# A two-layer block with linear attention, ALiBi attention and eight experts: first operands fetched by chunks, position rows made once, and the work around the score loop rearranged

## The diff under test

- **First operands by chunks.** `QV`, `QR` and `QP` move out of `OPS`'s memory, and the heads 0 and 1 are loaded chunk by chunk (`first_load`, 14 DMAs a chunk), between the stores of the projection. The order in which a pair takes the query chunks goes from 0, 3, 1, 2 to 0, 1, 2, 3.
- **Position rows once.** ACT makes those of eight heads at a time (96 rows, four instructions) during the first layer, SP stores them to a DRAM tensor `position_rows`, and one DMA a head brings them back. POOL's `rows` and ACT's `first_of` go. The position table that POOL's queue loads at the start has 96 rows in place of 12. `prepare`, which splits the slopes, moves from the projection to the first layer.
- **Routing.** The ranks are worked out by chunks in five larger steps (`rank`), three of four during the projection; the rest (`sort`) is laid into the first steps of the loop, two in each.
- **Expert biases.** The matmuls and copies that laid them into the accumulator (`turn_routing`, `output_biases`) go. Each block's bias is fetched with it, and DVE adds it as it copies the block out (`expert_out`, on ACT before).
- **Banks.** The two halves of an expert block share bank 5, the second nine steps after the first (it was four), and a-tiles have three banks.
- **Row maxima.** `rows_out` is issued from ACT's queue. A pair's loads are split: the second head's come eight steps after the first's, with a block's fetch between.
- **Steps.** The first block is at step 92 (84), its `down` at 18 steps (14); gathers are 3, 5 and 8 tiles at a time (6, 5, 5).

The DMAs that set `x_rows` to zero stand where they stood.

```diff
-ORDER = (0, 3, 1, 2)
+ORDER = (0, 1, 2, 3)
-FIRST_BLOCK, EVERY = 84, 20
+FIRST_BLOCK, EVERY = 92, 20
-DOWN_AT = {n + 14: b for n, b in BLOCK_AT.items()}
+DOWN_AT = {n + 18: b for n, b in BLOCK_AT.items()}
...
+            def first_load(c):
+
+                cols = slice(CH * c, CH * c + CH)
+                sp.wait_ge(parts_out[0], 16 * c + 16)
+                sp.wait_ge(parts_out[2], 16 * c + 16)
+                for h in range(2):
+                    sp.dma_start(OPS[0:POS, h, :, cols], all_rows[0, POS * h:POS * h + POS, :, cols]).then_inc(first_in[c], 16)
...
+            for c in range(NC):
...
+                if c:
+                    first_load(c - 1)
+            first_load(NC - 1)
...
-                p, rest = divmod(n - LEAD - 2, PER_PAIR)
+                p, rest = divmod(n - LEAD - 1, PER_PAIR)
                 if rest == 0 and 1 <= p < PAIRS - 1:
                     sp.wait_ge(b_scored, PER_PAIR * p)
                     load(2 * p + 2)
+                if rest == 8 and 1 <= p < PAIRS - 1:
                     load(2 * p + 3)
...
+            def position_rows(eight):
+
+                act.wait_ge(scl, 6)
+                act.wait_ge(cast_in, 32)
+                for side in range(2):
+                    wait(act, rows_kept[side], 16 * eight)
+                    act.activation(PROWS[side], POSR[:, side, :], ACT.Copy, scale=SCL[:, side, eight:eight + 1])\
+                        .then_inc(rows_made, 1)
...
+            def rows_out(m):
+
+                p, a = m // NC, ORDER[m % NC]
+                act.wait_ge(mt_copied, m + 1)
+                for j in range(2):
+                    act.dma_start(OPS[ROWS_A:ROWS_B, (2 * p + j) % 4, 0, CH * a:CH * a + CH].rearrange(
+                        "j (q t) -> j q t", q=TC), MT[3 * TC * j:3 * TC * j + 3 * TC, m % 2, :]).then_inc(mrow[m % NC], 16)
...
+            def expert_out(b):
...
+                dve.scalar_tensor_tensor(YB[:, b % 2, :].rearrange("p (q d) -> p q d", d=D),
+                                         B2B[:, b % 2:b % 2 + 1, :].broadcast_to([P, 2, D]), 2 * WS ** 2,
+                                         PS[7][:, :].rearrange("p (q d) -> p q d", d=D), ALU.mult, ALU.add).then_inc(ye_copied, 1)
...
                 else:
-                    pe.wait_ge(a_reduced, tile - 1)
-                bank = PS[tile % 4] if tile < WIDE else PS[tile % 2]
+                    pe.wait_ge(a_reduced, tile - 2)
+                if tile == WIDE:
+                    pe.wait_ge(sorting, SORTED)
+                bank = PS[tile % 4] if tile < WIDE else PS[(0, 1, 6)[tile % 3]]
```

More of the change, by code:

```diff
@@ L387, in _ @@
                              ONEB[0:3, :].unsqueeze(1).broadcast_to([3, NC, CH])).then_inc(ones_in, 16)
+            for m in range(4):
+                sp.wait_ge(parts_out[m], 16 * NC)
             load(2)
@@ L1021, in prepare @@
                                                  ALU.mult, ALU.add).then_inc(scl, 1)
-                dve.tensor_scalar(B1S[:, :, 0, :], B1[:, :, 0, :], WS, None, ALU.mult).then_inc(scl, 1)
-                dve.tensor_scalar(B1S[:, :, 2, :], B1[:, :, 0, :], 0.851, None, ALU.mult).then_inc(scl, 1)
-                dve.tensor_scalar(B1S[:, :, 1, :], B1[:, :, 1, :], 1.0, WS, ALU.add, ALU.mult).then_inc(b1_prep, 1)
+            front(0, True)
+            for c in range(NC):
+                if c + 1 < NC:
+                    front(c + 1, c + 2 < NC)
+                if c == NC - 1:
+                    gated(c - 1)
+                    norm_apply(0, NC)
+                back(c)
+                gate(c)
+                if c:
+                    next_stats(c - 1)
@@ new lines, in rank @@
+            def rank(c, k):
+                tiles = slice(TC * c, TC * c + TC)
+                own = LG[:, tiles, :].unsqueeze(3).broadcast_to([P, TC, E, E])
+                other = LG[:, tiles, :].unsqueeze(2).broadcast_to([P, TC, E, E])
+                lower = TAB[:, E * NT + 32:].rearrange("p (e f) -> p e f", e=E).unsqueeze(1).broadcast_to([P, TC, E, E])
+                if c == 0 and k == 0:
+                    dve.wait_ge(table_in, 16)
+                if k == 0:
+                    dve.wait_ge(lg_copied, TC * c + TC)
+                wait(dve, ranked, 5 * c + k)
+                if k == 0:
+                    ins = dve.tensor_tensor(RIVAL, other, own, ALU.is_gt)
+                elif k == 1:
+                    ins = dve.tensor_tensor(EQUAL, other, own, ALU.is_equal)
+                elif k == 2:
+                    ins = dve.tensor_tensor(EQUAL, EQUAL, lower, ALU.mult)
+                elif k == 3:
+                    ins = dve.tensor_tensor(RIVAL, RIVAL, EQUAL, ALU.add)
+                else:
+                    ins = dve.tensor_reduce(RANK[:, tiles, :], RIVAL, AX.X, ALU.add)
+                ins.then_inc(ranked, 1)
@@ L1512, in _ @@
             pe.wait_ge(cast_in, 32)
-            side_work = [(turn_routing, c) for c in range(NC)] + [(output_biases, r) for r in range(NT // 2)]
             for n in range(STEPS):
@@ L1586, in _shape_constants @@
     first = np.arange(E * NT) % NT == 0
[L1587 removed]
+    table = np.concatenate([np.where(first, 0.0, 1.0), SLOTS * np.arange(8), np.arange(24),
+                            np.tri(E, E, -1).ravel()])
     table = np.broadcast_to(table, (P, len(table))).astype(np.float32)
+    pos_rows, pick = np.tile(pos_rows, (H // 2, 1, 1)), np.tile(pick, (H // 2, 1, 1))
     return table, pos_rows.astype(np.float32), pick, masks.astype(np.float32), np.eye(P, dtype=np.float32), sel
```

469 lines of the change are left out of this document (204 added, 265 removed).

## The computation

```python
qkv = xn @ qkv_w.T + qkv_b                      # 16 heads of 16 features
scores = einsum('bqhd,bkhd->bhqk', q, k) * scale
scores = where(causal, scores + slope[h] * (k_pos - q_pos), NEG)
s = (softmax(scores) @ v) @ out_w.T + out_b
top_vals, top_idx = top_k(xn @ gate_w.T + gate_b, 2)      # of 8 experts
routing = softmax(top_vals)
for e in range(8):                              # 256 -> 512 -> 256
    h = xn @ w1[e].T + b1[e]
    y = h_glu * sigmoid(1.702 * h_glu) * (h_lin + 1)
    g += (y @ w2[e].T + b2[e]) * weight_of(e)
x = x + s * silu(g)
```

## Where the time went without the edit

| | before |
|---|---|
| median of 3 runs | 970.29 us (963.93 to 971.34) |
| the profiled execution | 966.41 us, its span 964.6 us |
| PE busy | 794.3 us (82%) |
| DVE busy | 635.0 us (66%) |
| ACT busy | 499.3 us (52%) |
| POOL busy | 315.6 us (33%) |
| mean granted TensorE clock | 0.927 |

### One profiled run, no edit

How to read it: one execution, slowest core, us unless ns; L and a number is a source line. 1 busy time by engine, 2 the same in 40 slices (tenths; PEclk the granted TensorE clock), 3 DMA queues, 4 the chain that set the end, 5 groups by cost and what they waited for, 6 DMA issues and landing times.

```text
span 964.6 us, 13782 instructions
## 1 busy us (share of the span) xinstructions
PE 794.3 (82%) x4909; PEld 387.3 (40%) x4910; DVE 635.0 (66%) x1197; ACT 499.3 (52%) x1030; POOL 315.6 (33%) x363
## 2 busy tenths in 40 slices
PE   4474669933889999999999999999899985878996
PEld 2242345412424444444444444444444432222443
DVE  5999997655956666666666676666667663884121
ACT  2343315871656555655555565555556553556441
POOL 2766963113670060042007004200700425450111
PEclk9787979875799999999999999999999998999895
DMA  9501302332223234316213431622354012111110
GB/s 321 176 0 66 109 22 88 115 116 76 95 99 94 55 103 86 99 55 108 69 55 105 84 99 53 111 68 55 91 97 101 27 62 66 56 55 42 69 34 33
DMA packets 72392, 80.03 MB, mean 83 GB/s; under 512 B 33561, under 2 KB 56020, under 8 KB 72196
## 3 DMA queue, kind: packets, MB, share of 16 engines
q1 hardware_dynamic: 67660, 68.84, 26.2%
q0 software_dynamic: 3296, 8.62, 2.9%
q10 hardware_dynamic: 1368, 1.70, 0.6%
HBM read 34.22 MB, written 26.74 MB: 63 GB/s over the span
## 4 chain that ended last, share of the span: by engine, by line
PE 55%; DVE 25%; issue 7%; POOL 3%; DMA 3%; ACT 3%; SPq 1%; POOLq 0%; ACTq 0%; DVEq 0%
PE bank L1466 13%; DVE PM L1163 11%; PE bank L1424 10%; PE bank L1444 7%; PE bank L1361 5%; PE bank L1371 5%; PE bank L1481 3%; DVE PR L960 3%; PE bank L1256 2%; PE bank L1508 2%; PE bank L1299 2%; DMA OPS<-qk_parts 2%; DVE YT L1062 2%; POOL XT L580 1%; POOL x_rows L569 1%
## 5 line engine op out<-in xcount | busy, mean ns | idle before, releaser
L1163 DVE TENSOR_REDUCE PM<-bank 128x1 f32<-128x512 f32 (+3 forms) x640 | 368.9, 606 | 212.9 <-PE bank L1427 156.1
L811 ACT ACTIVATE PR<-bank 128x512 f32<-128x512 f32 (+3 forms) x640 | 332.0, 536 | 297.9 <-PE bank L1444 148.6
L1424 PE MATMUL bank<-OPS 108*128 108x512 bf16 (+3 forms) x640 | 228.4, 360 | 72.8 <-DVE PM L1163 37.6
L1444 PE MATMUL bank<-OPS 111*128 111x512 bf16 (+3 forms) x640 | 224.9, 353 | 3.3 <-ACT PR L811 3.1
L1466 PE MATMUL bank<-PR,VS 128*17 128x512 f32 (+3 forms) x1280 | 155.1, 537 | 0.6 <-ACT PR L811 0.4
L540 POOL TENSOR_TENSOR NP<-NM,NIL 128x8 bf16<-128x8 f32 x32 | 6.5, 203 | 428.4 <-DVE NM L1171 428.4
L1424 PEld LDWEIGHTS bank<-OPS 108*128 108x128 bf16 x640 | 64.2, 100 | 191.7 <-DVE PM L1163 136.1
L1361 PE MATMUL bank<-WB 128*128 128x256 f16 x552 | 90.7, 272 | 0.0
L527 POOL TENSOR_TENSOR OPS<-POSR,SCL 12x2048 bf16<-12x2048 bf16 x24 | 87.8, 3680 | 7.6 <-PE bank L1447 7.6
L1444 PEld LDWEIGHTS bank<-OPS 111*128 111x128 bf16 x640 | 63.2, 99 | 39.2 <-ACT PR L811 15.9
L1361 PEld LDWEIGHTS bank<-WB 128*128 128x128 f16 x552 | 49.5, 99 | 44.6 <-issue 22.3
(11 more groups left out here) (187 smaller groups left out, 979.5 us busy)
## 6 DMA issues: line engine op xcount, KB each, us to landing
qk_parts<-OPS SPq DMA_DIRECT2D x16, 384.0 KB, 3.6
OPS<-qk_parts SPq DMA_DIRECT2D x32, 192.0 KB
x_rows<-PR SPq DMA_DIRECT2D x23, 256.0 KB, 3.5
WB<-W1H SPq DMA_DIRECT2D x23, 256.0 KB, 2.4
WB<-W1L SPq DMA_DIRECT2D x23, 256.0 KB, 2.4
WB<-in_w SPq DMA_DIRECT2D x23, 256.0 KB, 2.7
y_rows<-XT SPq DMA_DIRECT2D x23, 256.0 KB, 2.2
OPS<-qk_parts SPq DMA_DIRECT2D x32, 128.0 KB
```

Source lines behind the costliest of these rows:

```text
L811: act.activation(PR[:, tile % RING, off:CH], PS[2 + tile % 2][:, off:CH], ACT.Exp).then_inc(b_exped, 1)
L1163: dve.tensor_reduce(PM[:, c % 2, j, xq, gg:gg + 1], bank[:, 0:width], AX.X, ALU.max).then_inc(a_reduced, 1)
L1424: last = mm(bank[:, 0:width], OPS[0:ROWS_A, h % 4, 0, P * (TC * a + xq):P * (TC * a + xq) + P], OPS[0:ROWS_A, h % 4, 1, CH * gg:CH * gg + ...
L1444: last = mm(bank[:, off:CH], OPS[0:ROWS_B, h % 4, 1, P * k:P * k + P], OPS[0:ROWS_B, h % 4, 0, CH * b + off:CH * b + CH], start=True, stop ...
```

## Forecast, written ahead of the run

PE was taken to bound the long stage, waiting for reductions that free a-tile banks. From 966.4 us, -24 (first layer and projection included), -26.5 and -15 gave 900.9; +3.9 to the median made 905, range 876 to 942.

## Measured

Change in run time: -5.9%.

The changed kernel takes **912.55 us** (median of ten runs, 907.04 to 914.8) against 970.37 us (963.93 to 978.92) for the kernel before on the same chip: a ratio of 0.9405, 95% interval 0.9381 to 0.943. The profiled execution took 910.46 us, its span is 908.6. The forecast was 905, with a range of 876 to 942.

What follows compares the result with a forecast made beforehand.

Steps and rivals of the forecast that it cites:

- its own case: Whole kernel: the forecast's main outcome, a time of 890 to 925 us, chance 0.53.
- First layer, +2.7: First layer: `prepare` adds 1.7 us and the larger position table 1, position rows hide; +2.7 us (0 to +5).
- Start, -24: Score loop up to step 92: chunked loads and earlier routing bring step 92 to 281.7 from 305.7; -24 us (-18 to -30).
- Steps 92 to 564, -26.5: Long stage of b-tiles: 4.5 us saved a pair of heads over 5.9 pairs; -26.5 us (0 to -46).
- the third bank gives each episode one more step: Steps 92 to 564: each of a pair's four wait episodes behind a block's `up` gains 0.69 us of DVE's work.
- the halves nine steps apart make two shorter episodes of one: Steps 92 to 564: spread block halves split each wait; with the third bank 1.4 of 1.9 us, 5.6 a pair.
- +1.1 for ScalarE: Steps 92 to 564: row-maxima DMA issues on ACT show at two of four chunk ends; +1.1 us a pair (0 to +4).
- Last a-tiles, -15: Last 80 a-tiles: 10.3 us wait behind gathers goes, third bank gives one more pair's 4.5; -15 us (-8 to -22).
- no wait for POOL near the gathers: Last a-tiles: expected sign that PE no longer waits for POOL's maxima, later gathers ending ahead of them; 10.3 us wait gone.
- After step 640, 0: End of the kernel: no a-tile, block or row DMA is left and the work is the same; 0 us.
- The whole wait goes: Rival, chance 0.18: all 7.7 us of reduction waits a pair go and ACT's issues hide; 883 us.
- ACT takes DVE's place: Rival, chance 0.20: ACT's issues delay exponentials and gates, the pair stays at 84.5 us; about 931, 936 at worst.

Runs made afterwards that it cites:

- the best version: Changed kernel with POOL's scatter and gather groups cut anew and row-maxima copies issued by ScalarE for the first pair, by SyncE for the others: 897.85 us.

## Afterwards

### Why the prediction was right or wrong

The time is 7.6 us over the forecast, in its own case. All four stages missed, three of them short of the gain.

**First layer, +2.7.** `prepare` came between 42.4 and 45.6, some 3 us, and the larger position table did not hold the first chunk (it arrived at 7.50 in place of 7.69). But the layer's last sum ended at 153.9 against 149.7 before: +4.25. VectorE's four normalizations at 132.85 took 6.37 us (3.00 before). Of the thirteen traces that have the changed program up to there, two show 2.8 for them, and their layer ended at 150.6 and 150.8, only 1 us behind the kernel before. Four show 4.5 and seven 6.2 to 6.4, and these ended at 152.2 to 155.4. The kernel before has one trace. So the term varies from +1 to +6 with the execution, and whether the change makes the long case more frequent stays open.

**Start, -24 against -22.9.** Right in sum by luck, since its steps were off both ways. The first a-tile came at 204.0 (forecast 203.5). Then the rank operations took up to 1.42 us instead of 0.4, because POOL's low parts ran beside them; the forecast put the two side by side and priced neither for the other. Slots at 222.7 and scatters at 223.0 (216.5). The maxima of the second chunk came at 234.5 (228), those of the third at 250.9 (246). From there to step 92 PE needed 32 us and not 36, at full clock and with little to wait for. PE's granted clock was 0.50 (1.2 GHz) over the first 40 a-tiles, where the earlier trace rows had 0.84. This was not foreseen. It fell between 198 and 200, with PE busy for 3.0 of the 4 us from 196 to 200, and from 204 to 212 PE was busy for 2.97 of 8, waiting for reductions; it came back after 246, with PE busy for 5.5 of the 6 us before.

The parts are now priced: chunked loads 27.7, copies on ScalarE's queue 15.3, ranking early 9.0. They overlap, each being needed by the others, and their sum is no gain. The forecast had the second of these as a pure cost: it asked what SyncE's queue delays in the kernel before, and not what the loads on it would delay once PE came to them 27 us sooner.

**Steps 92 to 564, -26.5 against -18.2. This is the step that failed most.** It read "the third bank gives each episode one more step" and "the halves nine steps apart make two shorter episodes of one", 5.6 a pair, and +1.1 for ScalarE. Measured: bank 4.5, spread 0.25, ScalarE's issues 0.45, expert output -0.2 to +0.2. These alone would have given 84.5 - 4.75 + 0.45 = 80.2, next to the forecast's 80.0. But bank and spacing are worth this only in the new order. What is missing is the order of the chunks with its places, taken at nothing: it costs 4.2 a pair where two banks hold PE. The kernel with everything new but banks, spacing and order takes 81.85, 2.65 less than before. So the path is 84.5, to 81.85 by the rest of the change, to 86.1 by the new order, to 81.35 by bank and spacing. The forecast's mechanism, a third bank that ends the waits of the kernel before, did not make the gain. In the old order three banks would take some 81.55 (an estimate: 81.1 with the issues on SyncE, and 0.45 for them), 0.3 under the 81.85 with two. The third bank paid for the new order, and the chunked start needs this order in the first pair alone, as both experiments with the old order in the other pairs start as early (202.9 and 205.8).

The 2.65 go with PE's waits for reductions, 4.4 a pair before and 1.4 in the kernel with two banks and the old order. Which edit took them away was not tested. POOL's position rows, which stretched some products of VectorE's and were put at 1.3 a pair in the forecast but called covered, can be a part at most: between two groups of them, from 439 to 508 us, PE waited 3.2 of a pair's 4.4. The places of the blocks are the other candidate.

**ScalarE's issues.** 0.6 each was near the 0.72 of the median. That they would show at 1.1 a pair was twice too much. This row of ScalarE's queue is to be held against SyncE's L377 of the earlier trace rows:

```profile
L786 ACTq DMA_DIRECT2D OPS<-MT x64: 714/722/968, 219.8 to 836.2; - x64
```

By the rule weighed there (the Trainium skill, DMA: Bandwidth & Descriptors, Issuing engines are not separate DMA queues) issuing from a second engine saves only the time that the sequencer takes to start the transfer. The traces agree in the middle, where the move cost 0.45 a pair. They don't at the start, and there the measurement decides: of the 17.2 us that PE waited with the copies on SyncE, some 2 were SyncE's sequencer, and 14.5 were a small transfer that landed only behind the large ones issued ahead of it from the same engine; ScalarE's passed them.

**Last a-tiles, -15 against -11.5.** The 10.3 us went, but "no wait for POOL near the gathers" was wrong: 2.0 and 3.0 us came back at 768.3 and 805.0, and the recut groups returned 6.8. A transfer and its gap take 1.27 us. The first group, six transfers, was to be issued some 15 steps early; it began at 759.47, some nine steps ahead of its maxima, and ended at 766.8, too late for them. The third group had 16, some 20 us, and ended at 803.19. The 4.5 that the forecast gave the third bank here did not come either: with two banks this stage takes 72.3 us, with three 73.6.

**After step 640, 0 against -3.4.** The order of the chunks again: with the small chunk last, 5.6 us go back (54.2 against 48.6 with three banks).

**The rivals.** "The whole wait goes" is bounded by PE's busy 78.9, and the best version still takes 80.9. Of "ACT takes DVE's place" the place came true, since exponentials are what b-tiles wait for, but not the price: it is 6.4 us of weight loads that mostly lie under matmuls. The start came forward. An issue on ScalarE was never held for 2.3 us (0.97 at most).

### What to carry to other kernels

When a change brings a consumer forward, price every queue by what it will have in it at the new time, and not by whether anyone waits for it now: a small copy, harmless behind long loads until then, came to cost 17 us. Two edits in one change can be each other's price, as the order of the chunks and the third bank were, so an edit called neutral has to be costed against the bank or buffer count that it runs with. And where an in-order engine serves short urgent work between long groups, cut the groups by when the urgent work falls due: this was the cheapest 10 us here.

### What the runs showed of the hardware

VectorE's rank operations, with two operands in SBUF, took 1.0 to 1.4 us beside POOL's and 0.42 without. By the Trainium skill (SBUF — State Buffer, Who interferes with whom) a VectorE instruction with two inputs in SBUF contends with a POOL instruction that reads SBUF, and the one issued first decides which of them waits. The trace agrees in that none of the four above was longer by more than one of POOL's low parts (1.15 to 1.33 us).

How much VectorE loses beside POOL differs from one execution to the next. The same four VectorE instructions in the same program, the changed kernel and then the kernel with two banks:

```profile
132.85 6.37 DVE L859 TENSOR_SCALAR ACC<-XO,MV,RSTD 128x256 f32<-128x256 f32 x4
```
```profile
132.99 2.81 DVE L859 TENSOR_SCALAR ACC<-XO,MV,RSTD 128x256 f32<-128x256 f32 x4
```

POOL was busy beside both. That the order in which the two engines start makes the difference is likely, and not shown. It reached the first a-tile, which stood at 198.9 in the two profiled executions with 2.8 us and at 202.9 to 205.8 in the others whose loads come by chunks. Differences of a few microseconds between medians here are of that size, and the stages of the traces tell more than they do.

A small transfer issued behind large ones from the same engine landed 14.5 us after its issue, and the same kind of copy issued from another engine amid those loads landed in 5.4 us (from 236.6 to 242.0).
